# Three 512 KB transfers move from SyncE's list of DMAs to GpSimd's, in a four-layer graph-attention kernel

## The chip, the cores and the metric

One core of a Trainium2 chip. The metric is the device time of one execution in microseconds, the median of several runs. Before the change it is 4594.74 us (three runs, 4589.58 to 4597.59).

## What is computed

Four graph-attention layers follow each other, each with a residual and a layer norm, over a batch of 32 graphs with 512 nodes and 256 features in float32. All graphs share one adjacency matrix.

```python
x = _layernorm(x + _L0_gnn_ref(x, adj, ...))           # MLP 256->512, dense attention, MLP 512->256, masked attention
x = _layernorm(x + _L1_gnn_ref(x, adj, adj[None], ...))  # 8 heads, weighted by a prior, output projection
x = _layernorm(x + _L2_gnn_ref(x, adj, ...))           # 4 heads
x = _layernorm(x + _L3_gnn_ref(x, adj, ...))           # 4 heads

# an attention, as in layer 3 (q is the projected x):
e = e_src[:, :, None, :] + e_dst[:, None, :, :]
e = jnp.where(e >= 0, e, ALPHA * e)
e = jnp.where(mask, e, NEG_INF)
attn = jax.nn.softmax(e, axis=2)
h_prime = jnp.einsum('bijh,bjhd->bihd', attn, q)
```

The kernel counts five attentions, numbered 0 to 4: 0 and 1 belong to the reference's layer 0, and 2, 3 and 4 are its layers 1, 2 and 3.

## The kernel before, in words

One graph is one round. The work of a graph is cut into small steps (`xT.0`, `rest2.3.1`, ...), where the first number of a step is the attention or "layer" it belongs to. Each engine has a list of its steps, written out by hand in `SCHEDULE` (lines 33 to 86), and executes it in order once in each iteration of a loop. A step with `~` works on the graph of one iteration before, `~~` two, `~~~` three. So an iteration holds work of four graphs, and 35 iterations do the 32 graphs: four are written out in front, 28 loop, three drain behind (`whole_iteration`, line 428). The engines share nothing but semaphores: a step waits until a count is reached (`wait_ge`), and a wait holds all that stands behind it in the list of its engine.

The loop's seam is where the lists begin again. The end of the lists is layer 3's start for a graph: VectorE's `norm.2` (line 811) normalises, PE transposes that (`xT.3`, line 1114) and multiplies it with the weights (`h.3`), ScalarE copies the results (line 958) and then the score rows (`rows.3`, line 1008). With the same rows layer 3 goes on at the start of the lists in the next iteration.

The score rows have to be spread over all 128 partitions. SyncE (SP) does that by way of DRAM. `fw.l` (line 548) waits for the rows and writes them to a small DRAM tensor. `f1.l.h` (line 560) waits for that write and for a free one of three buffers, and reads the row of head h back into all partitions (256 KB). ScalarE's `step.l.h` (line 1049, four ACTIVATEs of line 1056) makes a 512 x 512 table of zeros and large values out of it. VectorE's `T.l.h` (line 840) masks it, `N.l.h` (line 846) takes its complement, and PE's `heads` and `heads_n` (line 1203) multiply by it.

SP's list also holds the three large transfers, 512 KB each, and begins with them:

- `load_x` (line 526) reads x of the graph into `x_in` for PE's `xT.0`, and waits until the `xT.0` before is done.
- `load_res` (line 535) reads the same x once more into `xB`, for the residual of `residual1` (line 792). It waits for `residual2` of the graph before (line 899), the last reader of `xB`.
- `store_y` (line 542) writes the output out of `tC`. It waits for `norm.4` (line 811), and `residual3` of layer 3 (line 916) waits for the store before it overwrites `tC`.

GpSimd (POOL) has few steps. `rest2.l.t` (line 594) subtracts two tables and waits for VectorE's `rest1` (line 834). `pT_sum` (line 600) adds four tiles. `rstd.l` (line 588) is a small power between VectorE's `stats` and `norm`. Its `rstd.2` and `rstd.4` stand at the end of its list and `rstd.3` behind the four `rest2.3`.

VectorE's list ends with `~norm.2 ~~stats.4.1 ~~stats.4.2 ~~stats.4.3 ~~norm.4 ~score.3.0 ~rows.3.0` and begins with `~~rows.3.1 ~~score.3.1`. ScalarE's begins with `~h.1.0 ~h.1.1 ~~exps.3 ~h.1.2 ~h.1.3 ~~step.3.0 ~~step.3.1 ~rows.1`.

Of the kernel before, what the change touches and what calls it, by code (L numbers as in the profile page):

```python
# [12 lines left out]
P = 128  # L13
# [18 lines left out]

SCHEDULE = {
    "sync": """
        load_x ~load_res ~~~store_y ~~f1.3.0 ~~f1.3.1 ~~f1.3.2 ~~f1.3.3 ~fw.1 ~f1.1.0 ~~fw.4 ~~f1.4.0 ~~f1.4.1
        ~~f1.4.2 ~fw.2 ~~f1.4.3 ~f1.2.0 fw.0 ~f1.2.1 ~f1.2.2 f1.0.0 ~f1.2.3 ~f1.2.4 ~f1.2.5 ~f1.2.6 ~f1.2.7
        ~fw.3""",
    "tensor": """
# [42 lines left out]
        ~all_v.0 ~all_v.1 ~step.2.4 ~all_v.2 ~all_v.3 ~step.2.5 ~step.2.6 ~~elu.4.0 ~step.2.7 ~~elu.4.1  # L81
        elu.0.0 elu.0.1 elu.0.2 ~oT elu.0.3 mlp2.0 ~xT.3 ~h.3.0 ~h.3.1 mlp2.1 ~h.3.2 ~h.3.3 ~rows.3""",
    "gpsimd": """
        ~~rest2.3.0 ~~rest2.3.1 ~~rest2.3.2 ~~rest2.3.3 ~~rstd.3 ~rstd.1 ~~rest2.4.0 ~~rest2.4.1 ~~rest2.4.2
        ~~rest2.4.3 ~rest2.2.0 ~rest2.2.1 ~rest2.2.2 ~rest2.2.3 pT_sum.0 pT_sum.1 pT_sum.2 ~rstd.2 ~~rstd.4""",
}


# [54 lines left out]
def build_program(nc, x_in, adj, mlp1_w, mlp1_b, mlp2_w, mlp2_b, W_fc, a_fc, W_hand, a_hand,  # L143
# [49 lines left out]
    with ExitStack() as ctx:  # L193
# [70 lines left out]
        L = {l: Layer() for l in HEADS}  # L264
# [159 lines left out]
        def score_columns(l):  # L424
            x, N, H = values(l), WIDTH[l], HEADS[l]
            return x[:, :, N:N + H], x[:, :, N + H:N + 2 * H]

        def whole_iteration(engine, name, steps_of, first):

            mine = [(behind, step, at) for behind, e, step, at in steps if e == name]

            def run(it):
                now = it
                for n, (behind, step, at) in enumerate(mine):
                    if isinstance(it, int):
                        if not 0 <= it - behind < ROUNDS:
                            continue
                    elif n % STEPS_A_REGISTER == 0:  # L440
                        by = n // STEPS_A_REGISTER + 1
                        now = Ahead(engine.snap(it + by), by)
# [40 lines left out]
        def _(sp):  # L483
# [3 lines left out]
                sp.dma_start(dst, src).then_inc(rest_loaded, 16)  # L487
                n_loads[0] += 1

            sp.dma_start(A.x_in[:, :, :], x_in[0:1, :, :].rearrange("o (t p) d -> p (o t) d", p=P)).then_inc(x_loaded.sem, 16)  # L490
            sp.dma_start(w1[:, :, :], mlp1_w.rearrange("(k p) n -> p k n", p=P)).then_inc(w1_loaded, 16)
            sp.dma_start(adj_int.rearrange("p (t n) -> p t n", t=NT),
                         adj.rearrange("(t p) n -> p t n", p=P)).then_inc(adj_loaded, 16)
# [25 lines left out]
            def graph(r):
                at, behind = r  # L520
                if isinstance(at, Ahead):
                    at, behind = at.value, behind + at.by
                return at - behind

            def steps_of(it):
                def load_x(r):
                    if r == (0, 0):
                        return
                    if follows(r):
                        sp.wait_ge(product_done["xT", 0].sem, product_done["xT", 0].upto(r, 0))  # L530
                    sp.nop(nofuse=True)
                    sp.dma_start(A.x_in[:, :, :], x_in[bass.ds(graph(r), 1), :, :].rearrange(
                        "o (t p) d -> p (o t) d", p=P)).then_inc(x_loaded.sem, 16)

                def load_res(r):
                    if follows(r):
                        sp.wait_ge(L[2].t_ready.sem, L[2].t_ready.upto(r, 0))
                    sp.nop(nofuse=True)
                    sp.dma_start(Bs.x[:, :, :], x_in[bass.ds(graph(r), 1), :, :].rearrange(
                        "o (t p) d -> p (o t) d", p=P)).then_inc(res_loaded.sem, 16)  # L540

                def store_y(r):
                    sp.wait_ge(L[4].norm_steps.sem, L[4].norm_steps.upto(r, 14))
                    sp.nop(nofuse=True)
                    sp.dma_start(y_out[bass.ds(graph(r), 1), :, :].rearrange(
                        "o (t p) d -> p (o t) d", p=P), C.t[:, :, :]).then_inc(y_stored.sem, 16)

                def fw(r, l):

                    if l in WIDE:  # L550
                        if follows(r):
                            sp.wait_ge(L[l].col_steps.sem, L[l].col_steps.upto(r, 0))
                    else:
                        if follows(r):
                            sp.wait_ge(L[l].step_ready.sem, L[l].step_ready.upto(r, 0))
                    sp.nop(nofuse=True)
                    sp.wait_ge(L[l].rows_out.sem, L[l].rows_out.upto(r, 1))
                    sp.dma_start(f1_dram[l][:, :], fr[l][0:HEADS[l], :]).then_inc(L[l].f1_written.sem, 16)
# [12 lines left out]
            whole_iteration(sp, "sync", steps_of, {})
            sp.wait_ge(y_stored.sem, 16 * ROUNDS)
# [2 lines left out]
        def _(gp):  # L575
# [710 lines left out]
```

## Time and profile before

| | |
|---|---|
| median of three runs | 4594.74 us |
| the profiled execution: its own time | 4596.06 us |
| the profiled execution: span of the profile | 4594.3 us |
| mean granted TensorE clock | 0.945 of full speed |
| PE, VectorE (DVE), ScalarE (ACT), GpSimd (POOL) busy | 88%, 81%, 57%, 20% of the span |
| DMA queue of SP (q1) | 208.58 MB, 14.3% of 16 engines' span |

The profile is of one execution. Busy time is an engine's instructions, not its waits; register, branch and DMA-issuing instructions are not counted in it. PE is TensorE's matmuls and PEld its weight loads. Rows of a timeline give the start, the time, the engine, the line of the kernel, the operation, output and inputs with their shapes, and the number of instructions merged (x8); a bracket at the end is the idle time of the engine just before, with what ended it. DMA issues stand on the queue of the engine that issues (SPq).

### The profile page before, as it was taken

The numbers are of one execution on the slowest core, as the hardware profiler recorded it, in microseconds if no ns is written. First come the engines' busy times: TensorE is split into PE (matmuls) and PEld (weight loads), VectorE is DVE, ScalarE is ACT, GpSimd is POOL, SyncE is SP. The second block draws the span as 40 slices with busy tenths as digits, with TensorE's granted clock in tenths as the row PEclk, the third lists the DMA queues.
The fourth block names the chain that finished last, engine by engine and source line by source line (L and its number), as shares of the span: only waits on it lengthen the run. The fifth ranks groups of instructions, "written<-read, shape, count | busy, mean of one in ns | idle before, by whom it ended". The sixth has DMA issues, their size and how long they took to land.

```text
span 4594.3 us, 125942 instructions
## 1 busy us (share of the span) xinstructions
PE 4023.2 (88%) x48676; PEld 3115.3 (68%) x48676; DVE 3712.4 (81%) x7308; ACT 2595.9 (57%) x4935; POOL 927.6 (20%) x620
## 2 busy tenths in 40 slices
PE   6898888898888898888898888998888988888964
PEld 4677766677666677666677666777666776666763
DVE  5688878788878798788797788887787888787876
ACT  2556555656555656555565555565556565555552
POOL 0122211212212222212222112222112122122221
PEclk8999999999999999999999999999999999999987
DMA  2111111111111111111111111111111011111110
GB/s 71 43 32 56 56 39 46 57 32 57 52 41 48 55 34 57 48 43 50 52 36 57 43 41 57 42 47 55 41 46 57 32 57 50 43 48 55 34 50 29
DMA packets 145205, 217.07 MB, mean 47 GB/s; under 512 B 17824, under 2 KB 68768, under 8 KB 144608
## 3 DMA queue, kind: packets, MB, share of 16 engines
q1 hardware_dynamic: 143808, 208.58, 14.3%
q8 instruction: 439, 7.19, 0.6%
q14 instruction: 158, 1.29, 0.1%
q10 hardware_dynamic: 800, 0.00, 0.0%
HBM read 190.58 MB, written 17.96 MB: 45 GB/s over the span
## 4 chain that ended last, share of the span: by engine, by line
PE 49%; DVE 21%; issue 11%; DMA 8%; ACT 7%; SPq 2%; DVEq 1%; POOL 0%; ACTq 0%; POOLq 0%
PE bank L1122 27%; PE bank L1203 14%; DMA f_rows<-f_dram 7%; DVE tm L844 5%; ACT tm L1056 4%; PE bank L1114 3%; PE bank L1248 3%; DVE nm L850 3%; DVE regionB L830 2%; DVE zbA L741 2%; PE bank L1231 2%; DVE regionC L837 1%; DVE regionA L732 1%; ACT rows L1008 1%; DVE qB L876 1%
## 5 line engine op out<-in xcount | busy, mean ns | idle before, releaser
L1056 ACT ACTIVATE tm<-f_rows,steep 128x512 bf16<-128x512 f32 x2048 | 1288.1, 709 | 189.4 <-DMA f_rows<-f_dram 135.8
L1203 PE MATMUL bank<-regionC,tm 128*128 128x65 bf16 x12288 | 490.5, 203 | 280.3 <-DVE regionC L837 253.2
L1203 PEld LDWEIGHTS bank<-regionC,tm 128*128 128x128 bf16 x12288 | 459.6, 103 | 295.6 <-issue 288.6
L597 POOL TENSOR_TENSOR regionC<-regionC 128x520 bf16<-128x520 f32 x256 | 391.0, 1547 | 1073.1 <-DVE regionC L837 1073.1
L591 POOL TENSOR_TENSOR rstd<-ve,minus_half 128x4 f32<-128x4 f32 x128 | 141.2, 1103 | 2051.2 <-DVE ve L809 2051.2
L844 DVE TENSOR_TENSOR tm<-tm,maskT 128x2048 bf16<-128x2048 bf16 x256 | 353.5, 1381 | 183.7 <-ACT tm L1056 181.3
L1203 PE MATMUL bank<-regionC,nm 128*128 128x65 bf16 x12288 | 461.4, 196 | 45.3 <-DVE nm L850 45.3
L1122 PE MATMUL bank<-wx,regionA 128*128 128x256 f32 (+1 forms) x2048 | 464.5, 382 | 5.6 <-DVE wx L632 5.6
L1203 PEld LDWEIGHTS bank<-regionC,nm 128*128 128x128 bf16 x12288 | 426.2, 99 | 56.2 <-issue 28.8
L1122 PE MATMUL bank<-regionA 128*128 128x512 f32 x1024 | 461.1, 598 | 0.0
L1203 PEld LDWEIGHTS bank<-regionB,tm 128*128 128x128 bf16 x12288 | 400.7, 97 | 59.4 <-issue 49.8
L1122 PEld LDWEIGHTS bank<-wx,regionA 128*128 128x128 f32 x2048 | 383.9, 190 | 61.7 <-DVE wx L632 6.4
L1203 PE MATMUL bank<-regionB,tm 128*128 128x66 bf16 x12288 | 412.1, 193 | 12.7 <-DVE tm L844 12.7
L844 DVE TENSOR_TENSOR tm<-tm,priorT 128x2048 bf16<-128x2048 bf16 x256 | 353.0, 1379 | 3.3 <-ACT tm L1056 3.3
L1042 ACT ACTIVATE vhC<-hpC 128x512 f32<-128x512 f32 x128 | 79.7, 623 | 455.5 <-DVE hpC L896 455.5
L1122 PEld LDWEIGHTS bank<-regionA 128*128 128x128 f32 x1024 | 190.2, 191 | 216.6 <-issue 216.6
L850 DVE TENSOR_TENSOR nm<-maskT,tm 128x2048 bf16<-128x2048 bf16 x256 | 313.9, 1226 | 1.0
L597 POOL TENSOR_TENSOR regionB<-regionB 128x528 bf16<-128x528 f32 x128 | 236.7, 1868 | 206.3 <-DVE regionB L837 206.3
L1122 PE MATMUL bank<-wx,xTC 128*128 128x264 f32 x1024 | 250.2, 398 | 15.9 <-ACT xTC L958 15.9
L1122 PE MATMUL bank<-hB,regionB 128*128 128x259 f32 x1024 | 239.6, 385 | 3.1 <-DVE regionB L737 3.1
L680 DVE TENSOR_REDUCE mx<-rows 2x1 f32<-2x512 f32 (+2 forms) x160 | 107.8, 674 | 160.8 <-ACT rows L1008 159.8
L1122 PEld LDWEIGHTS bank<-wx,xTC 128*128 128x128 f32 x1024 | 186.4, 192 | 68.8 <-ACT xTC L958 38.7
(152 smaller groups left out, 6968.2 us busy)
## 6 DMA issues: line engine op xcount, KB each, us to landing
f_rows<-f_dram SPq DMA_DIRECT2D x576, 256.0 KB, 3.3
x_in<-in_x_dram SPq DMA_DIRECT2D x32, 512.0 KB, 4.0
xB<-in_x_dram SPq DMA_DIRECT2D x32, 512.0 KB, 5.7
out_dram<-tC SPq DMA_DIRECT2D x32, 512.0 KB, 7.2
w<-in_L_gnn_mlp_w_dram SPq DMA_DIRECT2D x2, 512.0 KB, 7.7
regionC<-in_adj_dram SPq DMA_DIRECT2D x1, 1024.0 KB, 8.2
wx<-in_L_gnn_W_fc_dram SPq DMA_DIRECT2D x1, 1024.0 KB, 9.6
f_dram<-rows SPq DMA_DIRECT2D x64, 2.0 KB
```

The source lines that it names most:

```text
L591: gp.tensor_tensor(ly.rstd[:, :], ly.ve[:, :], minus_half[:, :], ALU.pow).then_inc(ly.rstd_ready.sem, 1)
L597: gp.tensor_tensor(flat(x2, t), flat(x1, t), upper(x1, t), ALU.subtract).then_inc(L[l].rest2_ready.sem, 1)
L680: ins = dve.tensor_reduce(ly.mx[0:2 * H, :], fr[l], AX.X, ALU.max)
L741: dve.reciprocal(A.rden[:, :], bank(("den",))[:, :]).then_inc(rden_ready.sem, 1)
L830: dve.tensor_tensor(x0[:, two, :, a, 0:F], h, x0[:, two, :, a, F:F + 1].broadcast_to([P, 2, H, F]), ALU.mult).then_inc(ly.product_ready.se ...
L844: dve.tensor_tensor(x, x, mask, ALU.min).then_inc(L[l].T_ready.sem, 1)
L850: dve.tensor_tensor(nm[nm_slot[job]][:, :, :].rearrange("p t n -> p (t n)"), maskT[:, :, :].rearrange("p t n -> p (t n)"), tm[tm_slot["T", ...
L1056: act.activation(tm[tm_slot[job]][:, t, :], f1_rows[f1_slot["f1", l, h]][:, :], ACT.Relu, scale=STEEP, bias=L[l].steep[:, t, h:h + 1]).the ...
L1114: last = pe.transpose(out[:, n * P:(n + 1) * P], src[:, t, k * P:(k + 1) * P], ident[:, :])
L1122: last = pe.matmul(out[:, 0:n], lhsT(k), rhs(k), start=(k == 0), stop=(k == K - 1))
L1203: last = pe.matmul(out[:, t * n:(t + 1) * n], w[:, j, t * P:(t + 1) * P], x, start=(t == 0 and j == 0 and part == 0), stop=(t == NT - 1 an ...
L1248: last = pe.matmul(out[:, n * D:(n + 1) * D], Bs.xT[:, k, t * P:(t + 1) * P], woT[:, k, :], start=(k == 0), stop=(k == KD - 1))
```

## The change

The three large transfers leave SP's list, and GpSimd issues them. `load_x` is GpSimd's first step; `store_y` comes behind the four `rest2.3`; `load_res` comes between `rstd.2` and `rstd.4` and has lost its `~`: it is issued at the end of an iteration for the graph of this iteration, where it was issued near the start of the next. What each waits for is the same. The read of the first x, which SP issued ahead of its other loads, is GpSimd's too. SP keeps the weights' loads at the start, `fw` and `f1`.

```diff
 SCHEDULE = {
     "sync": """
-        load_x ~load_res ~~~store_y ~~f1.3.0 ~~f1.3.1 ~~f1.3.2 ~~f1.3.3 ~fw.1 ~f1.1.0 ~~fw.4 ~~f1.4.0 ~~f1.4.1
+        ~~f1.3.0 ~~f1.3.1 ~~f1.3.2 ~~f1.3.3 ~fw.1 ~f1.1.0 ~~fw.4 ~~f1.4.0 ~~f1.4.1
         ~~f1.4.2 ~fw.2 ~~f1.4.3 ~f1.2.0 fw.0 ~f1.2.1 ~f1.2.2 f1.0.0 ~f1.2.3 ~f1.2.4 ~f1.2.5 ~f1.2.6 ~f1.2.7
         ~fw.3""",
...
     "gpsimd": """
-        ~~rest2.3.0 ~~rest2.3.1 ~~rest2.3.2 ~~rest2.3.3 ~~rstd.3 ~rstd.1 ~~rest2.4.0 ~~rest2.4.1 ~~rest2.4.2
-        ~~rest2.4.3 ~rest2.2.0 ~rest2.2.1 ~rest2.2.2 ~rest2.2.3 pT_sum.0 pT_sum.1 pT_sum.2 ~rstd.2 ~~rstd.4""",
+        load_x ~~rest2.3.0 ~~rest2.3.1 ~~rest2.3.2 ~~rest2.3.3 ~~~store_y ~~rstd.3 ~rstd.1 ~~rest2.4.0 ~~rest2.4.1
+        ~~rest2.4.2 ~~rest2.4.3 ~rest2.2.0 ~rest2.2.1 ~rest2.2.2 ~rest2.2.3 pT_sum.0 pT_sum.1 pT_sum.2 ~rstd.2
+        load_res ~~rstd.4""",
 }
...
-            sp.dma_start(A.x_in[:, :, :], x_in[0:1, :, :].rearrange("o (t p) d -> p (o t) d", p=P)).then_inc(x_loaded.sem, 16)
...
-                def load_x(r):
-                    if r == (0, 0):
-                        return
-                    if follows(r):
-                        sp.wait_ge(product_done["xT", 0].sem, product_done["xT", 0].upto(r, 0))
-                    sp.nop(nofuse=True)
-                    sp.dma_start(A.x_in[:, :, :], x_in[bass.ds(graph(r), 1), :, :].rearrange(
-                        "o (t p) d -> p (o t) d", p=P)).then_inc(x_loaded.sem, 16)
...
+                def load_x(r):
+                    if follows(r):
+                        gp.wait_ge(product_done["xT", 0].sem, product_done["xT", 0].upto(r, 0))
+                    gp.nop(nofuse=True)
+                    gp.dma_start(A.x_in[:, :, :], x_in[bass.ds(graph(r), 1), :, :].rearrange(
+                        "o (t p) d -> p (o t) d", p=P)).then_inc(x_loaded.sem, 16)
...
```

`load_res` and `store_y` move in the same way, with `gp` in the place of `sp`.

## Rows read from the trace of the kernel before

**Rows 1.** The page, chain that ended last: share of the span by engine

```profile
PE 49%; DVE 21%; issue 11%; DMA 8%; ACT 7%; SPq 2%; DVEq 1%; POOL 0%; ACTq 0%; POOLq 0%
```

**Rows 2.** Timeline of SP's DMA issues at the seam, from 2140 us

```profile
2145.74 0.26 SPq L558 DMA_DIRECT2D f_dram<-rows  x1
2146.72 0.39 SPq L532 DMA_DIRECT2D x_in<-in_x_dram  x1
...
2148.82 10.35 SPq L566 DMA_DIRECT2D f_rows<-f_dram  x4
```

**Rows 3.** ScalarE: timeline at the first, a middle and the last seam; line 1056

```profile
213.92 5.01 ACT L1056 ACTIVATE tm<-f_rows,steep 128x512 bf16<-128x512 f32 x8 [2.96 <-DMA f_rows<-f_dram]
...
2151.42 0.39 ACT L958 ACTIVATE hB<-bank 128x258 f32<-128x258 f32 x1 [0.48 <-PE bank L1122]
2156.21 5.01 ACT L1056 ACTIVATE tm<-f_rows,steep 128x512 bf16<-128x512 f32 x8 [4.41 <-DMA f_rows<-f_dram]
...
4381.35 5.01 ACT L1056 ACTIVATE tm<-f_rows,steep 128x512 bf16<-128x512 f32 x8 [4.55 <-DMA f_rows<-f_dram]
...
  DMA f_rows<-f_dram: 135.8, 64
```

**Rows 4.** Timeline of VectorE and of PE behind ScalarE's stop

```profile
2158.80 1.23 DVE L844 TENSOR_TENSOR tm<-tm,maskT 128x2048 bf16<-128x2048 bf16 x1 [5.09 <-ACT tm L1056]
...
2161.32 3.68 PE L1203 MATMUL bank<-regionC,tm 128*128 128x65 bf16 x64 [8.87 <-DVE regionC L837]
```

**Rows 5.** Timeline of SP and ScalarE in the drain of the loop

```profile
4505.10 0.39 SPq L545 DMA_DIRECT2D out_dram<-tC  x1
4506.14 6.99 SPq L566 DMA_DIRECT2D f_rows<-f_dram  x4
4548.81 0.26 SPq L558 DMA_DIRECT2D f_dram<-rows  x1
4550.20 6.22 SPq L566 DMA_DIRECT2D f_rows<-f_dram  x4
...
4510.18 9.91 ACT L1056 ACTIVATE tm<-f_rows,steep 128x512 bf16<-128x512 f32 x16 [3.25 <-issue]
...
4553.47 9.91 ACT L1056 ACTIVATE tm<-f_rows,steep 128x512 bf16<-128x512 f32 x16 [2.48 <-DMA f_rows<-f_dram]
```

**Rows 6.** Timeline of GpSimd around the seam

```profile
2135.50 1.02 POOL L591 TENSOR_TENSOR rstd<-ve,minus_half 128x4 f32<-128x4 f32 x1 [31.86 <-DVE ve L809]
2139.36 1.01 POOL L591 TENSOR_TENSOR rstd<-ve,minus_half 128x4 f32<-128x4 f32 x1 [2.84 <-DVE ve L809]
...
2161.26 4.12 POOL L597 TENSOR_TENSOR regionC<-regionC 128x520 bf16<-128x520 f32 x2 [5.41 <-DVE regionC L837]
```

**Rows 7.** The page, DMA issues: count, KB each, median us from issue to landing

```profile
xB<-in_x_dram SPq DMA_DIRECT2D x32, 512.0 KB, 5.7
out_dram<-tC SPq DMA_DIRECT2D x32, 512.0 KB, 7.2
```

**Rows 8.** Timeline of VectorE and of PE in front of the seam

```profile
2136.63 1.38 DVE L819 TENSOR_SCALAR xC<-tB,mv,rstd 128x256 f32<-128x256 f32 x4 [1.21 <-POOL rstd L591]
...
2140.40 1.38 DVE L819 TENSOR_SCALAR tC<-tC,mv,rstd 128x256 f32<-128x256 f32 x4 [1.12 <-POOL rstd L591]
2144.41 0.17 DVE L708 TENSOR_SCALAR steep<-hC 128x16 f32<-128x16 f32 x1 [2.63 <-ACT hC L958]
...
2138.80 1.04 PE L1114 MATMUL bank<-ident,xC 128*128 128x128 f32 x8
```

**Rows 9.** Timeline of VectorE, the overwriting of tC behind the seam

```profile
2182.04 0.68 DVE L916 SCALAR_TENSOR_TENSOR tC<-hpC,xC 128x512 f32<-128x512 f32 x1
```

**Rows 10.** Timeline of PE at the start of the program

```profile
24.20 16.13 PE L1122 MATMUL bank<-wx,regionA 128*128 128x256 f32 x64 [5.55 <-DVE wx L632]
```

**Rows 11.** Groups of VectorE's instructions, shapes apart: count, busy us, mean ns

```profile
L708 DVE TENSOR_SCALAR steep<-hB 128x32 f32<-128x32 f32 x32 | 31.9, 998 | 0.0
```

**Rows 12.** Timeline of PE, later matmuls of line 1203

```profile
2169.55 1.13 PE L1203 MATMUL bank<-regionC,tm 128*128 128x65 bf16 x32
```

More of the change, by code:

```diff
@@ L426, in score_columns, with graph @@
             return x[:, :, N:N + H], x[:, :, N + H:N + 2 * H]
+        def graph(r):
+            at, behind = r
+            if isinstance(at, Ahead):
+                at, behind = at.value, behind + at.by
+            return at - behind
         def whole_iteration(engine, name, steps_of, first):
@@ L517, in _ @@
             assert n_loads[0] == N_REST - 1
[L519 to L523, printed above, removed]
-            def steps_of(it):
-                def load_x(r):
-                    if r == (0, 0):
-                        return
-                    if follows(r):
-                        sp.wait_ge(product_done["xT", 0].sem, product_done["xT", 0].upto(r, 0))
-                    sp.nop(nofuse=True)
-                    sp.dma_start(A.x_in[:, :, :], x_in[bass.ds(graph(r), 1), :, :].rearrange(
-                        "o (t p) d -> p (o t) d", p=P)).then_inc(x_loaded.sem, 16)
[L535 to L546, printed above, removed]
+            def steps_of(it):
                 def fw(r, l):
@@ L567, in f1 @@
                         L[l].f1_loaded[h].sem, 16)
-                return {"load_x": load_x, "load_res": load_res, "store_y": store_y, "fw": fw, "f1": f1}
+                return {"fw": fw, "f1": f1}
             whole_iteration(sp, "sync", steps_of, {})
@@ L587, in steps_of, with load_res, store_y @@
             def steps_of(it):
+                def load_x(r):
[4 more added lines that the diff above has]
+                        "o (t p) d -> p (o t) d", p=P)).then_inc(x_loaded.sem, 16)
+                def load_res(r):
+                    if follows(r):
+                        gp.wait_ge(L[2].t_ready.sem, L[2].t_ready.upto(r, 0))
+                    gp.nop(nofuse=True)
+                    gp.dma_start(Bs.x[:, :, :], x_in[bass.ds(graph(r), 1), :, :].rearrange(
+                        "o (t p) d -> p (o t) d", p=P)).then_inc(res_loaded.sem, 16)
+                def store_y(r):
+                    gp.wait_ge(L[4].norm_steps.sem, L[4].norm_steps.upto(r, 14))
+                    gp.nop(nofuse=True)
+                    gp.dma_start(y_out[bass.ds(graph(r), 1), :, :].rearrange(
+                        "o (t p) d -> p (o t) d", p=P), C.t[:, :, :]).then_inc(y_stored.sem, 16)
                 def rstd(r, l):
@@ L608, in pT_sum @@
                                      ALU.add).then_inc(pT_summed.sem, 1)
-                return {"rstd": rstd, "rest2": rest2, "pT_sum": pT_sum}
+                return {"rstd": rstd, "rest2": rest2, "pT_sum": pT_sum,
+                        "load_x": load_x, "load_res": load_res, "store_y": store_y}
             whole_iteration(gp, "gpsimd", steps_of, {})
```

## The prediction

> **What bounds the kernel now.** I read the page's chain first: besides TensorE's 49% and VectorE's 21% it gives 8% of the span to DMA [rows 1]. PE is the busiest engine, but in these 8% it waits with everybody else. The place is the seam between two iterations of the loop. I follow one seam, at 2145 us, and the others repeat it.
>
> SP's own timeline comes next [rows 2]. At 2145.74 SP writes layer 3's score rows to DRAM (fw.3). Then its list has the three big transfers, load_x, load_res and store_y, 512 KB each; only the first of the three issues is shown, the others follow at 0.72 us. Only behind them, at 2148.82, comes f1.3.0, which reads the first row back, broadcast to 128 partitions. All these use one queue. ScalarE's timeline shows the other end [rows 3]: its last copy ends at 2151.42 + 0.39 = 2151.81, then it stands still 4.41 us until f1.3.0 has landed, at 2156.21. So f1.3.0 takes 7.39 us from issue to use. VectorE waits for the steps that ScalarE makes of that row (5.09 us idle) and PE for VectorE (8.87 us) [rows 4]: no engine has other work there, so a microsecond saved at f1.3.0 is one saved in the iteration.
>
> How much that is over the span: ScalarE waits for such rows 64 times, 135.8 us in all. 31 of the stops are f1.3.0's, one at each seam from the first to the last shown (2.96 and 4.55 us) [rows 3]; added up they make 108.8 us, 3.5 us each. The other 33 (27.0 us) are nearly all f1.4.0's, with nothing large in front of them, and the change leaves them.
>
> **What the change does at the seam.** The drain of the loop has f1 reads with nothing in front [rows 5]: fw at 4548.81, f1 at 4550.20, used at 4553.47. So 1.39 us pass from one issue to the other (the read waits for the write) and 3.27 us from issue to use. Put into the seam: issue at 2145.74 + 1.39 = 2147.13, landing at 2150.40. That is 1.69 us from the three issues taken out (the 2.1 us between 2146.72 and 2148.82, less what the wait for fw's write takes back) and 7.39 - 3.27 = 4.12 us from the queue being empty, 5.81 us together. ScalarE uses only 4.41 of them, as it is not free before 2151.81: the next thing late is its copy of h.1.3, which hangs on PE. 1.41 us stay as a margin here, and more where the stop is shorter.
>
> **A transfer still running beside f1.3.0** is the first unknown cost. load_x is first on GpSimd's list, behind rstd.4, which ends at 2140.37 [rows 6]; its own wait (xT.0 of the graph before) was met some 100 us earlier. The other bound is again in the drain: a read that had one 512 KB store 1.04 us in front of it took from 4506.14 to 4510.18, 4.04 us instead of 3.27 (the profile names no releaser for that stop; I read it as the transfer) [rows 5]. One neighbour costs 0.77 us, inside the margin. I take zero, but leave 3 us over the span for seams where the margin is too small.
>
> **GpSimd's three issues.** No row shows a DMA issued by GpSimd. Below stands SP's issue, 0.39 us [rows 2]; the nearest rows on the engine itself are rstd, 1.01 us for almost no data, and rest2, up to 2.06 us beside VectorE [rows 6]; above stands a whole transfer of xB, 5.7 us from issue to landing [rows 7]. I take 1.0 to 2.1 us, since it is an instruction of this engine, and keep 0.4 and 5.7 as ends. Now each place:
> - load_res stands between rstd.2 and rstd.4. Its wait (residual2 of the graph before) is met before rstd.2 can start, so nothing behind it is held by that. GpSimd is idle there from 2136.52 to 2139.36, 2.84 us [rows 6], and norm.4, which waits for rstd.4, ends at 2141.78, 2.63 us before VectorE's next instruction [rows 8]. So 5.5 us are free: cost nothing, 0.2 us a seam at the upper end.
> - load_x: behind it on GpSimd comes rest2.3.0, which needs layer 3's products and so cannot start before the rows that fw.3 writes at 2145.74 are there [rows 2]. From 2140.37 that is 5.4 us at least. Cost nothing.
> - store_y goes behind rest2.3.3, which ends at 2165.38 [rows 6]. With 2.1 us of issue and 7.2 us of transfer [rows 7] it is stored by 2174.7. VectorE overwrites tC at 2182.04 [rows 9]. All this moves forward by the same 4.4 us: 7 us of cover. Behind it GpSimd has rstd.3, which waits for that same overwriting. Cost nothing.
> - At the end the last store is issued by GpSimd: 1 us once. At the start x lands later, behind GpSimd's constants; PE has 5.55 us of idle in front of layer 0's products there, waiting for VectorE's weights [rows 10]. Cost nothing, 2 us if that cover were gone.
>
> **The sum:** 4596.1 us of the profiled run, less 108.8, plus 3 for the seams with too small a margin, plus 1 for the last store: 4491 us. The profiled run is 1.3 us above the median of 4594.7, which changes nothing. I count faster or slower from 0.2% (9 us), about the spread of the three runs shown.
>
> **VectorE beside GpSimd: the cost that could turn it round.** norm.2 runs on VectorE at 2136.63 to 2138.01, just as load_res would now be issued, and xT.3 waits for it on PE at 2138.80: 0.79 us of cover [rows 8]. The trace shows that the two engines hinder each other: the small TENSOR_SCALAR of line 708 takes 0.17 us with GpSimd idle [rows 8] and 1.00 us beside rest2 [rows 11], 0.82 us more. norm.2 is four TENSOR_SCALARs. If none is held, nothing; if one is, 0.82 - 0.79, still nothing; if all four are, 3.3 - 0.8 = 2.5 us a seam, 77 us. I take nothing, since norm.2 starts at once on rstd.2 while GpSimd has still to fetch its waits and the issue. The Trainium skill (SBUF — State Buffer, section SBUF: two separate sides) says that descriptors of a GpSimd DMA are written by that engine and cannot be while a VectorE instruction holds the port pair that both share; by it load_res would be the one that waits, which is free here. The same page (Who interferes with whom) adds that whichever starts first holds the pair for its whole instruction, which is the danger if load_res gets in first; no row here shows it for a DMA.
>
> **Rivals.**
> - *The bytes stay in front* (chance 0.14). If load_x and load_res from GpSimd come so late or so slowly that they still share the DMA engines with f1.3.0, only the issue time is saved: 1.69 x 31 = 52 us, 4544 us. For it: load_x comes last in front of the seam. Against it: load_res can start 9 us earlier than now, load_x 5 us, store_y leaves the seam, and one neighbour cost only 0.77 us. The Trainium skill's DMA: Bandwidth & Descriptors (Issuing engines are not separate DMA queues) says just this: DMAs of all issuers end on the same 16 engines and interleave, and a second issuer saves only issue time. It holds for bytes moved at the same moment; here the moment changes too.
> - *norm.2 held four times* (0.08): 4491 + 77 = 4568 us.
> - *Slower* (0.13): load_res needs GpSimd as long as a transfer of xB takes, 5.7 us, and norm.2 stands behind all of it: 5.7 - 0.79 = 4.9 us a seam, 152 us against the 105 gained, 4643 us. It decides from 4.2 us of holding on. For it: the held TENSOR_SCALAR of line 708. Against it: no GpSimd row is over 2.2 us.
> - *Faster still* (0.05): after its idle time PE runs 64 matmuls in 3.68 us where 32 take 1.13 at the higher of its two clock levels [rows 4, 12], 1.4 us lost a seam. If the shorter idle time kept the clock up, up to 43 us more: 4448 us.
>
> **How the numbers follow.** The forecast has 0.60, and its own range is 4475 to 4510. The range reaches from 4455 to 4570, from part of the clock's gain to norm.2 held four times. Between that and the slower rival lie outcomes within 0.2%, 0.05 taken from the two. So faster 0.83, same 0.05, slower 0.12.
>
> **What would show it.** Right: in SP's timeline f1.3.0 follows fw.3 by some 1.4 us, ScalarE's stops at line 1056 fall from 135.8 to some 30 us, PE's idle time at the seam from 7 to 9 us to some 4, and norm.2 keeps its 1.4 us. Wrong: norm.2 longer or starting later, rstd.4 late behind load_res by more than 5 us, VectorE's line 916 waiting for the store, or f1.3.0 still landing 7 us after its issue.

## The result and the profile after

The changed kernel takes 4512.35 us (median of four runs, 4507.61 to 4516.24) against 4595.23 us for the kernel before, measured beside it: a ratio of 0.9821, 95% interval 0.9804 to 0.9838, 83 us less. The profiled execution took 4507.61 us with a span of 4506.0 us. The forecast was 4491 us: the side and the mechanism are right, the gain is a fifth smaller than the 105 us of the sum. That lies 2 us above the range of the forecast itself (4475 to 4510) and inside the whole range (4455 to 4570).

From the page of the changed kernel: the DMA queues (packets, MB, share), the chain by engine, and the DMA issues (KB each, median us to landing).

```profile
q1 hardware_dynamic: 93120, 158.25, 11.1%
q0 software_dynamic: 13824, 50.34, 3.3%
...
PE 56%; DVE 20%; issue 12%; ACT 7%; DMA 4%; DVEq 1%; ACTq 0%; POOL 0%; SPq 0%; POOLq 0%
...
f_rows<-f_dram SPq DMA_DIRECT2D x576, 256.0 KB, 3.2
...
xB<-in_x_dram POOLq DMA_DIRECT2D x32, 512.0 KB, 4.4
out_dram<-tC POOLq DMA_DIRECT2D x32, 512.0 KB, 3.4
```

DMA's share of the chain fell from 8% [rows 1] to 4%. The 50 MB of the three transfers now run on a queue of their own, and xB and the output land in 4.4 and 3.4 us instead of 5.7 and 7.2 [rows 7].

What ScalarE waited for DMA at its steps (line 1056) in the changed kernel, us and times, where the kernel before had 135.8 us and 64 stops [rows 3]:

```profile
  DMA f_rows<-f_dram: 32.8, 38
```

The 27 stops at the seams inside the loop are gone. Of the 38 that are left, four are f1.3.0's, 3.7 us together, at seams of the unrolled iterations, where ScalarE is free some 3.5 us earlier than in the loop; the others (29.1 us) are nearly all f1.4.0's, as before.

Timelines of the changed kernel: GpSimd and VectorE ahead of a seam, then SP, ScalarE, VectorE, PE and GpSimd at it, the counterpart of [rows 2 to 4], and from 2388.48 on VectorE, GpSimd and PE two seams later.

```profile
2097.28 0.80 POOL L578 DMA_DIRECT2D xB<-in_x_dram  x1
...
2101.50 0.79 POOL L571 DMA_DIRECT2D x_in<-in_x_dram  x1
...
2097.44 1.70 DVE L819 TENSOR_SCALAR xC<-tB,mv,rstd 128x256 f32<-128x256 f32 x4 [1.21 <-POOL rstd L590]
...
2106.55 0.26 SPq L537 DMA_DIRECT2D f_dram<-rows  x1
2107.94 9.67 SPq L545 DMA_DIRECT2D f_rows<-f_dram  x4
...
2114.38 0.39 ACT L958 ACTIVATE hB<-bank 128x258 f32<-128x258 f32 x1 [1.33 <-PE bank L1122]
2114.67 5.00 ACT L1056 ACTIVATE tm<-f_rows,steep 128x512 bf16<-128x512 f32 x8
...
2117.24 1.22 DVE L844 TENSOR_TENSOR tm<-tm,maskT 128x2048 bf16<-128x2048 bf16 x1 [2.37 <-ACT tm L1056]
...
2110.54 3.81 PE L1122 MATMUL bank<-wx,xTA 128*128 128x258 f32 x8
...
2119.77 3.68 PE L1203 MATMUL bank<-regionC,tm 128*128 128x65 bf16 x64 [3.93 <-DVE regionC L837]
...
2114.96 2.06 POOL L596 TENSOR_TENSOR regionC<-regionC 128x520 bf16<-128x520 f32 x2 [12.68 <-DVE regionC L837]
...
2123.77 0.78 POOL L584 DMA_DIRECT2D out_dram<-tC  x1
...
2388.48 1.64 DVE L844 TENSOR_TENSOR tm<-tm,maskT 128x2048 bf16<-128x2048 bf16 x1 [0.58 <-ACT tm L1056]
2390.04 2.08 DVE L837 TENSOR_TENSOR regionC<-regionC 128x1040 f32<-128x1040 f32 x1
...
2387.99 3.04 POOL L596 TENSOR_TENSOR regionC<-regionC 128x520 bf16<-128x520 f32 x2 [12.52 <-DVE regionC L837]
...
2383.57 2.01 PE L1122 MATMUL bank<-wx,xTA 128*128 128x258 f32 x8
...
2392.27 3.68 PE L1203 MATMUL bank<-regionC,tm 128*128 128x65 bf16 x64 [5.62 <-DVE regionC L837]
```

Read it from SP downwards. f1.3.0 follows fw.3 by 1.39 us, where it took 3.08 [rows 2]. ScalarE goes from its last copy (2114.38) straight into step.3.0 (2114.67), without a stop. VectorE's wait for ScalarE is 2.37 us, PE's wait for VectorE 3.93 us; they were 5.09 and 8.87 [rows 4]. Over the whole span PE's wait for VectorE at this place (us, times, longest), before and then changed:

```profile
PE bank L1203 <- DVE regionC L837: 253.2, 32, 9.7
```

```profile
PE bank L1203 <- DVE regionC L837: 152.7, 32, 8.9
```

One seam isn't the mean. So I took the 24 middle seams of each kernel and put each one's events in us behind the start of VectorE's reduction of layer 3's rows (line 680), which the change does not move. The tables below hold the means of these. A ratio is always to the kernel before as measured beside that kernel (medians of 4595.23 to 4600.68 us).

### The profile page after: what moved, and what is told of

Read it like the earlier page. It is cut to its first block, busy times and chain, and to the rows that moved or that the text cites. A ratio compares the mean times of both kernels' runs of the same rounds, so it can differ in the third digit from the quotient of the medians.

```text
span 4506.0 us, 125858 instructions
## 1 busy us (share of the span) xinstructions
PE 4033.0 (90%) x48676; PEld 3126.9 (69%) x48676; DVE 3726.4 (83%) x7308; ACT 2593.2 (58%) x4935; POOL 1002.5 (22%) x716
## 3 DMA queue, kind: packets, MB, share of 16 engines
q8 instruction: 441, 7.23, 0.6%
## 4 chain that ended last, share of the span: by engine, by line
PE 56%; DVE 20%; issue 12%; ACT 7%; DMA 4%; DVEq 1%; ACTq 0%; POOL 0%; SPq 0%; POOLq 0%
PE bank L1122 31%; PE bank L1203 16%; DVE tm L844 5%; ACT tm L1056 3%; PE bank L1114 3%; PE bank L1248 3%; DVE nm L850 2%; DMA f_rows<-f_dram 2%; DVE regionB L830 2%; PE bank L1231 2%; DVE zbA L741 2%; DVE regionC L837 2%; DVE regionA L732 1%; DVE qB L876 1%; ACT rows L1008 1%
## 5 line engine op out<-in xcount | busy, mean ns | idle before, releaser
L1203 PE MATMUL bank<-regionC,tm 128*128 128x65 bf16 x12288 | 493.1, 203 | 178.1 <-DVE regionC L837 152.7
L1203 PE MATMUL bank<-regionB,tm 128*128 128x66 bf16 x12288 | 412.1, 193 | 12.4 <-DVE tm L844 12.4
```

The lines of the kernel that those rows point to most:

```text
L1203: last = pe.matmul(out[:, t * n:(t + 1) * n], w[:, j, t * P:(t + 1) * P], x, start=(t == 0 and j == 0 and part == 0), stop=(t == NT - 1 an ...
```

## The experiments

Of a long line of a list an edit shows only the part that changes.

### Who issues, how many bytes, how long an issue takes

**sp_late**, an edit of the kernel before: SP keeps the three transfers, but later in its list.

```
-        load_x ~load_res ~~~store_y ~~f1.3.0 ~~f1.3.1 ~~f1.3.2 ~~f1.3.3
+        ~~f1.3.0 ~~f1.3.1 ~~f1.3.2 load_x ~load_res ~~~store_y ~~f1.3.3
```

> The kernel before, with SP still issuing all three transfers, but behind f1.3.2 instead of ahead of f1.3.0. Theory A (only the place in front of f1.3.0 cost time, not who issues): f1.3.0 follows fw.3 by 1.4 us and lands 3.2 us later as in the changed kernel, the three transfers are all in time (x has some 20 us until xT.0, y some 25 until VectorE overwrites tC), so the time is that of the changed kernel, 4500 to 4525 us. Rival B (a separate issuer is needed, because on SP the bytes then stand in front of f1.3.3, fw.1 and f1.1.0): step.3.1 to step.3.3 or VectorE's line 703 wait for rows instead, 1 to 2 us a seam, 4545 to 4575 us.

**pool_seam**, an edit of the changed kernel: GpSimd issues all three, at the seam.

```
-        load_x ~~rest2.3.0 ~~rest2.3.1 ~~rest2.3.2 ~~rest2.3.3 ~~~store_y
+        load_x ~load_res ~~~store_y ~~rest2.3.0 ~~rest2.3.1 ~~rest2.3.2 ~~rest2.3.3
...
-        load_res ~~rstd.4
+        ~~rstd.4
...
+                    if not isinstance(r[0], int):
+                        gp.wait_ge(L[3].rows_out.sem, L[3].rows_out.upto((r[0], 2), 1))
```

> The changed kernel, but GpSimd issues all three transfers at the seam itself, starting when layer 3's rows are out, as SP did: the issue time is off SP, the bytes are still in front of or beside f1.3.0. Theory A (the bytes decide, whoever issues them): f1.3.0 is issued at 1.4 us behind fw.3 as in the changed kernel but lands some 7 us later, 8.5 to 9 us behind the rows' reduction where ScalarE is free at 7.3, so 1.2 to 1.7 us a seam come back: 4550 to 4565 us. Rival B (GpSimd's queue is apart from SP's, so f1.3.0 is not held): f1.3.0 lands 3.2 us after its issue, 4505 to 4525 us.

**few_bytes**, an edit of the kernel before: the three issues stay on SP, in front.

```
+                def part(r, x):
+                    return x if isinstance(r[0], int) else x[:, 0:1, 0:64]
...
-                    sp.dma_start(A.x_in[:, :, :], x_in[...]).then_inc(x_loaded.sem, 16)
+                    sp.dma_start(part(r, A.x_in[:, :, :]), part(r, x_in[...])).then_inc(x_loaded.sem, 16)
```

(the same for the other two)

> The kernel before with the three transfers at their old place on SP, but in the loop each moves 1/16 of its bytes (32 KB instead of 512 KB); the rest of x, of the residual's x and of the output isn't moved. Theory A (bytes, not issue time, made the stop): f1.3.0 is issued at 3.1 us as before and lands some 3.3 us later, at 6.4, just ahead of ScalarE's being free at 7.0 to 7.3, so that the stop is gone in most seams: 4510 to 4535 us. Rival B (the issue time on SP is the larger part): f1.3.0 still lands at 9 us or later and the time is 4560 us or more.

**x_on_sp**, an edit of the changed kernel.

```
-        ~~f1.3.0 ~~f1.3.1 ~~f1.3.2 ~~f1.3.3
+        load_x ~~f1.3.0 ~~f1.3.1 ~~f1.3.2 ~~f1.3.3
...
-        load_x ~~rest2.3.0
+        ~~rest2.3.0
```

> The changed kernel, with load_x alone given back to SP, in front of f1.3.0; load_res and store_y stay with GpSimd. Theory A (one transfer of 512 KB in front fits into the margin, as the prediction took it): f1.3.0 is issued at 1.4 to 1.8 us and lands at 5.3 to 6.3, ahead of ScalarE's 7.3, and the time stays within 8 us of the changed kernel, 4504 to 4520 us. Rival B (each transfer in front costs its share of the 5.6 us): f1.3.0 lands a third of the way back or more, f1.3.1 with it, and the time is 4530 us or more.

Means of 24 seams (us behind the reduction), and the whole kernel:

| | before | changed | sp_late | pool_seam | few_bytes | x_on_sp |
|---|---|---|---|---|---|---|
| f1.3.0 issued | 3.07 | 1.50 | 1.48 | 1.48 | 2.93 | 1.63 |
| f1.3.0 landed | 10.32 | 4.71 | 4.81 | 7.42 | 6.36 | 6.05 |
| f1.3.2 landed | 11.62 | 7.44 | 8.05 | 12.54 | 8.62 | 8.69 |
| ScalarE free | 7.01 | 7.30 | 7.23 | 7.26 | 7.18 | 7.30 |
| step.3.0 starts | 10.42 | 7.30 | 7.23 | 7.69 | 7.24 | 7.33 |
| heads.3.0.0 starts | 15.53 | 12.70 | 12.60 | 12.85 | 12.62 | 12.69 |
| xT.0 starts | 29.97 | 27.18 | 27.12 | 27.77 | 27.06 | 27.06 |
| one iteration | 139.07 | 136.40 | 136.38 | 137.00 | 136.24 | 136.24 |
| kernel, median | 4595.23 | 4512.35 | 4510.88 | 4526.04 | 4518.30 | 4531.51 |
| ratio to before | 1 | 0.9821 | 0.9810 | 0.9837 | 0.9828 | 0.9858 |
| its interval | | 0.9804 to 0.9838 | 0.9796 to 0.9823 | 0.9824 to 0.9851 | 0.9815 to 0.9842 | 0.9843 to 0.9874 |

*sp_late* gives the changed kernel's time, as theory A had it: who issues does not matter, the place in front of f1.3.0 does. The three issues stand behind the first three reads in SP's timeline, and nobody waits for what they carry:

```profile
2109.86 1.31 SPq L566 DMA_DIRECT2D f_rows<-f_dram  x3
2111.51 0.39 SPq L532 DMA_DIRECT2D x_in<-in_x_dram  x1
```

*pool_seam* lies between its two theories. SP's, GpSimd's and ScalarE's timelines at one of its seams:

```profile
2114.59 0.26 SPq L537 DMA_DIRECT2D f_dram<-rows  x1
2116.04 9.11 SPq L545 DMA_DIRECT2D f_rows<-f_dram  x4
...
2115.36 0.80 POOL L573 DMA_DIRECT2D x_in<-in_x_dram  x1 [6.13 <-ACT rows L1010]
...
2116.90 0.76 POOL L586 DMA_DIRECT2D out_dram<-tC  x1
...
2122.18 5.01 ACT L1058 ACTIVATE tm<-f_rows,steep 128x512 bf16<-128x512 f32 x8 [1.41 <-DMA f_rows<-f_dram]
```

f1.3.0 is issued at the usual 1.45 us behind fw.3, beside the three issues of the other engine. Over the seams it takes 7.42 - 1.48 = 5.94 us to land, against 3.21 in the changed kernel. So a queue of its own does not shield it. The Trainium skill says so (DMA: Bandwidth & Descriptors, section Issuing engines are not separate DMA queues): DMAs of all issuers run on the same 16 engines and interleave, and another issuer saves only issue time. The trace agrees, with 2.7 us of delay. But only 0.43 us of stop comes of it, since most of the delay falls into the time before ScalarE is free, and heads.3.0.0 is only 0.15 us later. Another 0.44 us is lost behind it, up to xT.0. ScalarE's next stops are as large: f1.3.1 stops it in 8 of the 24 seams, 9.2 us in all, and f1.3.2, which lands 5 us later than in the changed kernel, in 2 (1.7 us); in the changed kernel neither does.

*few_bytes* is the counterpart: the issues stay, the bytes go, and f1.3.0 lands at 6.36, before ScalarE is free, as theory A had it. The loop is as fast as in the changed kernel. (Outside the middle of the loop it is some 10 us slower; the unrolled iterations still move everything.) So issue time and bytes, 1.6 and 4.0 us of the landing, do not add up in the time, as only 3.4 of the 5.6 us were needed: without the bytes alone the stop ends, and without the issues alone, in pool_seam, f1.3.0 lands 2.9 us earlier and 0.43 us of the stop stay.

*x_on_sp* came out as its rival B said, at 4531 us, yet for another reason. In the loop it is theory A: f1.3.0 lands 1.3 us later, the iteration isn't longer. The time went at the start, where my edit put the first load of x behind SP's loads of the weights. PE's timeline at the start, of x_on_sp and then of the changed kernel (there with layer 0's products, too):

```profile
35.66 1.94 PE L1114 MATMUL bank<-ident,x_in 128*128 128x128 f32 x8 [35.66 <-DMA x_in<-in_x_dram]
```

```profile
11.03 1.94 PE L1114 MATMUL bank<-ident,x_in 128*128 128x128 f32 x8 [11.03 <-DMA x_in<-in_x_dram]
...
24.99 14.13 PE L1122 MATMUL bank<-wx,regionA 128*128 128x256 f32 x64 [2.07 <-DVE wx L632]
```

24.6 us later at the start, less 0.16 x 31 = 5 us in the loop, is the 19 us between the two medians. In the loop one transfer of 512 KB in front is free.

### Where the rest of the gain went

In the middle of the loop ScalarE's stop was 10.42 - 7.01 = 3.41 us, and the iteration became 2.67 us shorter. The first table has the 0.74 us in three parts: ScalarE is free 0.29 us later (so step.3.0 moved by 3.12), heads.3.0.0 moved by 2.83 only (another 0.29), the iteration by 2.67 (0.16). All edits here are of the changed kernel, but for before_h_end.

**step_first**

```
-        ~h.1.0 ~h.1.1 ~~exps.3 ~h.1.2 ~h.1.3 ~~step.3.0 ~~step.3.1
+        ~h.1.0 ~h.1.1 ~~exps.3 ~~step.3.0 ~h.1.2 ~h.1.3 ~~step.3.1
```

> The changed kernel, with step.3.0 moved ahead of the copies of h.1.2 and h.1.3 on ScalarE. Theory A (with f1.3.0 landed at 4.7 us, the copy of h.1.3, which hangs on PE, is what holds step.3.0 and what ate the rest of the predicted gain): step.3.0 starts at 4.8 to 5.0 us behind the reduction instead of 7.3, T.3.0 takes up VectorE's idle 2.4 us and starts at 7.5 to 8.2 instead of 9.9, heads.3.0.0 at 10.5 to 11 instead of 12.7: 1.7 to 2.2 us a seam, 4445 to 4465 us. Rival B (T.3.0 and rest1.3.1 beside GpSimd's rest2, or rows.1 late behind the copies, set the end): heads.3.0.0 moves by less than 0.5 us and the time stays at 4495 to 4520 us.

**rest2_late**

```
-                    gp.wait_ge(L[l].rest1_ready.sem, L[l].rest1_ready.upto(r, t // 2 + 1))
+                    gp.wait_ge(L[l].rest1_ready.sem, L[l].rest1_ready.upto(r, 2 if l == 3 else t // 2 + 1))
```

> The changed kernel, but GpSimd's rest2.3.0 and rest2.3.1 wait for both of VectorE's rest1.3 instead of the first, so that T.3.0 and rest1.3.1 no longer run beside them. Theory A (their overlap is a part of what is missing from the predicted gain): T.3.0 falls from 1.42 to 1.22 us and rest1.3.1 from 1.34 to 1.23, heads.3.0.0 starts 0.3 us earlier and the time falls by 6 to 12 us, to 4500 to 4506 us. Rival B (the overlap only moves on to T.3.1, N.3.0 and T.3.2, which then are late, or PE is the bound behind heads.3.0.0 anyway): within 5 us of the changed kernel or slower, 4507 to 4525 us.

**h_end**, and **before_h_end** with the same edit of the kernel before; PE's list, then ScalarE's:

```
-        ~~score.3 ~h.1.2 ~h.1.3 ~rows.1
+        ~~score.3 ~rows.1
...
-        ~rows.3 h.1.0 h.1.1
+        ~rows.3 h.1.0 h.1.1 h.1.2 h.1.3
...
-        ~h.1.0 ~h.1.1 ~~exps.3 ~h.1.2 ~h.1.3 ~~step.3.0
+        ~h.1.0 ~h.1.1 ~h.1.2 ~h.1.3 ~~exps.3 ~~step.3.0
```

> The changed kernel, with PE's products h.1.2 and h.1.3 moved ahead of the loop's edge and their copies on ScalarE ahead of exps.3, so that neither step.3.0 nor step.3.1 hangs on them. Theory A (the place of h.1.3 in front of step.3.0 is what ate the rest of the gain, and step_first won little only because step.3.1 stayed behind the copies): step.3.0 starts at 4.8 us, step.3.1 at 7.4, heads.3.0.0 at 10.5 to 11.2 instead of 12.7, h.1.2 and h.1.3 take 1.9 us of PE at its higher clock instead of 3.8: 1.0 to 1.8 us a seam, 4455 to 4480 us. Rival B (PE's clock takes it back: after the idle time at the seam PE runs at the lower level until some 17 us behind the reduction, so that an earlier start of heads.3.0.0 is an earlier start at half speed): 0.3 to 0.7 us a seam, 4490 to 4503 us.

> The kernel before (SP issues the three transfers in front of f1.3.0), with the edit of h_end. Theory A (in the kernel before f1.3.0's landing at 10.3 us sets the seam and h.1.3 doesn't): step.3.0 still starts at 10.3 to 10.5 us and the time stays within 12 us of the kernel before, 4585 to 4605 us. Rival B (the work that PE does at the lower clock at the seam counts by itself): 1 us a seam or more is won, 4570 us or less.

**h_end_rest2_late** has both edits, and **h_end_rest2_late_swap** one more:

```
-        ~~heads_n.3.0.1 ~~heads_n.3.1.0 ~~heads_n.3.1.1
+        ~~heads_n.3.1.0 ~~heads_n.3.0.1 ~~heads_n.3.1.1
```

> The two edits of h_end and rest2_late together. If both theories A hold, another 0.3 us a seam below h_end: 9 us less than it. If the overlap of rest2 with VectorE costs nothing, the same as h_end within 5 us.

> h_end_rest2_late with heads_n.3.0.1 behind heads_n.3.1.0 on PE, so that the products that need rest2 come one place later. Theory A (the wait for rest2, 1.3 us a seam, is what keeps h_end_rest2_late from its gain): the wait falls to 0.3 us or less and 0.6 to 1.0 us a seam are won, 4475 to 4487 us. Rival B (VectorE's N.3.1 is late instead, or the clock takes it back): 4497 to 4510 us.

Means of 24 seams again; in brackets what the instruction took:

| | changed | step_first | rest2_late | h_end | h_end_rest2_late | ..._swap |
|---|---|---|---|---|---|---|
| ScalarE starts step.3.0 | 7.30 | 4.84 | 6.80 | 5.13 | 5.15 | 5.08 |
| T.3.0 | 9.88 (1.42) | 7.94 (1.22) | 9.37 (1.23) | 8.41 (1.22) | 8.36 (1.22) | 8.15 (1.22) |
| rest1.3.1 | 11.22 (1.34) | 9.07 (1.95) | 10.52 (1.23) | 9.55 (2.05) | 9.50 (1.23) | 9.29 (1.23) |
| T.3.1 | 12.56 (1.22) | 10.98 (2.03) | 11.82 (1.23) | 11.52 (2.03) | 10.66 (1.22) | 10.46 (1.22) |
| heads.3.0.0 starts | 12.70 | 11.17 | 11.90 | 11.75 | 10.88 | 10.67 |
| xT.0 starts | 27.18 | 26.76 | 28.01 | 27.19 | 26.83 | 26.35 |
| one iteration | 136.40 | 136.04 | 137.29 | 136.29 | 136.00 | 135.84 |
| kernel, median | 4512.35 | 4504.22 | 4533.21 | 4514.37 | 4505.81 | 4500.62 |
| ratio to before | 0.9821 | 0.9794 | 0.9853 | 0.9809 | 0.9798 | 0.9792 |
| its interval | 0.9804 to 0.9838 | 0.9780 to 0.9807 | 0.9837 to 0.9868 | 0.9795 to 0.9824 | 0.9784 to 0.9811 | 0.9779 to 0.9806 |

*step_first* missed theory A's time and lies in rival B's range, but not by its condition: step.3.0 does start 2.5 us earlier and heads.3.0.0 1.5 us earlier, so the copy of h.1.3 did hold them. The iteration got only 0.36 us of it. VectorE, GpSimd and PE at one seam of it:

```profile
2113.63 1.22 DVE L844 TENSOR_TENSOR tm<-tm,maskT 128x2048 bf16<-128x2048 bf16 x1
2114.76 2.10 DVE L837 TENSOR_TENSOR regionC<-regionC 128x1040 f32<-128x1040 f32 x1
2116.78 2.07 DVE L844 TENSOR_TENSOR tm<-tm,maskT 128x2048 bf16<-128x2048 bf16 x1
...
2113.80 7.95 POOL L596 TENSOR_TENSOR regionC<-regionC 128x520 bf16<-128x520 f32 x4 [12.52 <-DVE regionC L837]
...
2117.00 3.92 PE L1203 MATMUL bank<-regionC,tm 128*128 128x65 bf16 x64 [2.58 <-DVE regionC L837]
```

rest1.3.1 and T.3.1 now run beside GpSimd's rest2 and take 2.1 us each instead of 1.2. And PE, having started earlier, stays longer at its lower level. Windows of step_first from the start of heads.3.0.0 on, then of the changed kernel, around h.1.2 and h.1.3 at two seams and from the start of heads.3.0.0 on (the columns: window, its length, busy us of PE, PEld, DVE, ACT and POOL, granted clock, DMA share, GB/s):

```profile
2117.00:2121.00 4.00, 3.86 (x64) 3.54 (x64) 3.94 (x5) 4.00 (x7) 4.00 (x3) 0.50 0.19 70
2121.00:2125.20 4.20, 4.19 (x69) 4.17 (x70) 4.20 (x6) 0.88 (x2) 1.48 (x2) 0.50 0.36 125
```

```profile
2110.05:2114.75 4.70, 4.30 (x10) 2.99 (x10) 3.96 (x8) 1.26 (x6) 0.00 (x0) 0.50 0.34 128
...
2383.40:2386.00 2.60, 2.18 (x10) 1.59 (x10) 2.18 (x6) 1.28 (x6) 0.00 (x0) 1.00 0.70 243
...
2119.75:2123.55 3.80, 3.78 (x66) 3.71 (x66) 3.74 (x5) 3.77 (x7) 3.80 (x2) 0.51 0.18 58
2123.55:2126.00 2.45, 2.40 (x67) 2.26 (x68) 2.45 (x3) 1.76 (x3) 1.00 (x2) 1.00 0.47 158
```

In the changed kernel the granted clock is back at 1.00 (2.4 GHz) after the first 64 products; in step_first it is 0.50 (1.2 GHz) for 8 us.

*rest2_late* shows the price of the overlap and why it stands there. T.3.0 and rest1.3.1 fall to 1.23 us each, and from step.3.0 to heads.3.0.0 it takes 5.10 us instead of 5.40: 0.30 us, as expected. But rest2 ends later, and PE's heads_n.3.0.1 waits for it. A new row among PE's waits (us, times, longest):

```profile
PE bank L1203 <- POOL regionC L596: 46.1, 32, 1.7
```

PE loses 1.4 us a seam there for the 0.3 won; the iteration is 0.89 us longer and the kernel 21 us slower than the changed one. Rival B was right on the side, but the time lies above its range, and what is late is not VectorE: PE waits for rest2 itself.

*h_end* has the same time as the changed kernel within the intervals, though step.3.0 starts 2.2 us earlier: rest1.3.1 and T.3.1 stretch to 2.0 us, as in step_first, so that heads.3.0.0 starts only 0.95 us earlier, and behind it this is lost again, up to xT.0. The time lies above the ranges of both theories. A part is what rival B named: from heads.3.0.0 to xT.0 the granted clock is at the lower level for 6.0 us on average, as in step_first, and in the changed kernel for 4.7. The rest I have not divided. *before_h_end* (4605.26 us, ratio 1.0014, interval 1.0005 to 1.0024) is the control. Its ScalarE stops, where the kernel before has 135.8 us:

```profile
  DMA f_rows<-f_dram: 189.1, 62
```

ScalarE is free 2.2 us earlier and waits that much longer for f1.3.0, which still lands at 10.3 us: theory A. *h_end_rest2_late* takes 8.6 us less than h_end, the 9 us expected if the overlap costs what rest2_late showed. It has rest2_late's wait, too; its PE waits, and then those of its *swap*:

```profile
PE bank L1203 <- DVE nm L850: 47.6, 33, 14.1
PE bank L1203 <- POOL regionC L596: 43.2, 32, 1.7
```

```profile
PE bank L1203 <- DVE nm L850: 77.1, 91, 13.9
```

In the swap the wait for rest2 is gone and most of it has turned into waiting for VectorE's N steps (line 850): 5 us won, the range that its rival B gave. This is the lowest median, 4500.62 us, 0.3% below the changed kernel's; as the two intervals touch, that is not clear of the noise.

### PE's idle time and its clock

**clock_fill**

```
-                    for t in range(NT):
+                    for t in [*range(NT)] * (4 if l == 1 else 1):
                         last = pe.transpose(out[0:2 * H, t * P:(t + 1) * P], x[:, t, N:N + 2 * H], ident[:, :])
```

> The changed kernel, with PE's four transposes of rows.1 done four times over (the same values into the same bank), which fills 3.0 of the 3.9 us that PE otherwise stands idle ahead of heads.3.0.0. Theory A (heads.3.0.0 and heads.3.1.0 run at the lower clock level because PE idles in front of them): the clock is back at the higher level earlier, the two take 2.0 to 3.0 us instead of 3.6, and 0.5 to 1.2 us a seam are won: 4475 to 4498 us. Rival B (the clock doesn't come back sooner, or VectorE's T and N set the pace behind heads.3.0.0): within 6 us of the changed kernel, 4506 to 4520 us.

**fill_in_loop**

```
-                    for t in range(NT):
+                    for t in [*range(NT)] * (4 if l == 1 and not isinstance(r[0], int) else 1):
```

> clock_fill, with the repeated transposes in the loop's body alone and not in the unrolled iterations in front of it, so that the loop's first instruction stands where it stands in the changed kernel. Theory A (clock_fill lost its 3 us a seam because its 12 added instructions for each unrolled iteration moved the loop's start, and PE ran out of fetched instructions in the middle of h.1.2): the stall on issue in h.1.2 is gone, ScalarE is free at 7.3 us again, and the time is 4520 us or less; of this, 4475 to 4498 us if the fuller PE also brings its clock back sooner, 4500 to 4520 us if not. Rival B (the stall comes with the added instructions, wherever they stand, or with the repeated transposes themselves): PE stands again 2 to 3 us in h.1.2 and the time is 4575 us or more.

clock_fill took 4592.86 us (0.9991, 0.9982 to 1.0000): the whole gain was gone, for a reason that neither theory had. PE's timeline at a seam of it, and a row of its waits:

```profile
2141.15 0.70 PE L1122 MATMUL bank<-wx,xTA 128*128 128x258 f32 x2
2144.13 2.74 PE L1122 MATMUL bank<-wx,xTA 128*128 128x258 f32 x6 [2.27 <-issue]
```

```profile
PE bank L1122 <- issue: 74.8, 28, 3.4
```

In the middle of h.1.2 PE stands 2 to 3 us with nothing to wait for, and everything behind it is 3 us late. The repeated transposes come after this place; what they moved is the place of the loop in PE's program. fill_in_loop has them in the loop alone and takes 4512.46 us (0.9817, 0.9802 to 0.9832); the row reads

```profile
PE bank L1122 <- issue: 0.8, 1, 0.8
```

as in the changed kernel. So theory A holds for the stall. On the second question the time is the same, though the granted clock's mean over the span rose from 0.950 to 0.963 and ScalarE is free at 6.86 instead of 7.30. These means mix two kinds of seams. Here is a window of the first kind, from the copy of h.1.2 to heads.3.0.0, then one of the second kind, a seam later, from just behind the start of heads.3.0.0 on; and VectorE's timeline at the first:

```profile
2382.40:2388.70 6.30, 1.92 (x17) 1.30 (x18) 5.72 (x6) 6.25 (x12) 3.12 (x3) 1.00 0.13 44
```

```profile
2525.50:2532.30 6.80, 6.70 (x121) 6.37 (x118) 6.74 (x8) 5.15 (x9) 4.41 (x3) 0.54 0.36 118
```

```profile
2384.89 1.65 DVE L844 TENSOR_TENSOR tm<-tm,maskT 128x2048 bf16<-128x2048 bf16 x1 [0.57 <-ACT tm L1056]
2386.45 2.08 DVE L837 TENSOR_TENSOR regionC<-regionC 128x1040 f32<-128x1040 f32 x1
```

In 11 of the 24 seams the clock stays up until heads.3.0.0 and ScalarE is free by 6.3 us. T.3.0 and rest1.3.1 then take 3.7 us instead of 2.45, beside rest2, and heads.3.0.0 starts at 12.3 to 12.4, only 0.3 to 0.4 us earlier than the changed kernel's mean. But xT.0 starts at 26.4, 0.8 us earlier, and the iteration takes 135.75 us instead of 136.40. In the other 13 ScalarE is free at 7.6 us, xT.0 starts at 27.9 and the iteration takes 137.0: in 8 of them the clock falls again behind the start of heads.3.0.0 and stays at the lower level for 6.8 us (0.54 in the second window), against 3.4 us in the first kind. So a seam in which the clock stays up is shorter by 0.65 us; the filling got this in fewer than half of the seams, and the others lost about as much. Why the two kinds alternate no run here shows.

## Why the prediction was right, and where not

- **The bound and the place: right.** The stops inside the loop are gone. PE's wait for VectorE at the seam fell from 253.2 to 152.7 us in 32 times, 7.9 to 4.8 us each (forecast: to some 4).
- **f1.3.0's landing: right.** Forecast 5.81 us earlier (1.69 of issue, 4.12 of bytes); measured 10.32 - 4.71 = 5.61 (1.57 and 4.04). The margin was larger than the 1.41 us of the one seam: 2.6 us on average. The 3 us set aside for seams with too small a margin were needed: 3.7 us of stops stayed, at four seams of the unrolled iterations.
- **GpSimd's issues: cheaper than taken.** 0.75 to 0.91 us against 1.0 to 2.1, inside the ends. That load_res costs nothing held, but not for the reason given, that norm.2 starts while GpSimd has still to fetch the issue: in all 24 seams the issue starts 0.15 us ahead of norm.2. norm.2 starts as before and is 0.08 us longer in 21 seams and 0.32 in 3 (on average 1.49 instead of 1.38). The cover of 0.79 us took that, and xT.3 starts unchanged; norm.4 ends 0.2 us later, into 2.2 us of idle time. load_x and the store cost nothing. From the last seam to the end it is 1.1 us longer (forecast 1). At the start x lands 5.7 us later and PE's idle time in front of layer 0's products shrinks from 5.55 [rows 10] to 2.07 us: hidden, as forecast.
- **The step that failed** is "no engine has other work there, so a microsecond saved at f1.3.0 is one saved in the iteration". It made 105 us of the stops; 83 came. Of 3.41 us a seam, 0.74 stay out, 23 us over 31 seams. First 0.29: ScalarE is free later, because PE runs h.1.2 and h.1.3 at its lower clock level in more seams (3.81 us for 8 products at 2110.54, where the windows of the changed kernel show a granted clock of 0.50, against 2.01 at 2383.57, at 1.00; on average the two span 3.2 us, before 2.9; ScalarE is free by 6.3 us in 3 of 24 seams, before in 7). I had named h.1.3 as next late, and taken its time from a seam of the early kind. Second 0.29: T.3.0 and rest1.3.1, 1.22 and 1.23 us in the kernel before, take 1.42 and 1.34, because they now lie beside rest2.3.0 and rest2.3.1, as at 2388.48 and 2390.04 in the timelines of the changed kernel. The stop had kept VectorE and GpSimd apart: GpSimd did have other work there. Third 0.16, behind heads.3.0.0; how that divides among PE's clock, VectorE and rest2 I have not separated. Taken seam by seam, the shortfall sits where h.1.3 is late: in the changed kernel an iteration takes 135.7 us from the 3 early seams on, 3.4 us less than the mean before, and 136.5 from the 21 others; in the kernel before, where f1.3.0 landed later still, the two kinds differ by little (138.9 and 139.2). Three seams are few, but fill_in_loop's 11 early ones give the same 135.75.
- **Rivals.** "The bytes stay in front" would have been 4544 us; with the bytes really kept at the seam pool_seam took 4526, since a late f1.3.0 costs only what lies behind ScalarE's being free. "norm.2 held" and "slower" did not occur. (One argument against "slower" was misread: GpSimd does have a row over 2.2 us before, 2.64 for a pT_sum; it is still under the 4.2 that would decide.) "Faster still: PE's clock" gave little (mean granted clock 0.945 before, 0.950 after), since in 21 of the 24 seams h.1.2 and h.1.3 run partly or wholly at the lower level; what the higher one is worth there, fill_in_loop's two kinds of seams show: 0.65 us an iteration, 20 us over 31 seams.

## What to carry to other kernels

A stop's length is only the upper bound of what its removal gives: list for every engine, the off-path ones too, what it does during the stop, since this is what the released work will run beside. What mattered was the place in the queue in front of the one small transfer that is awaited; another engine wasn't needed, and moving the big ones three places down in the same list gave the same time. When an experiment adds instructions to a program with a loop, look first at where its engine stands on "issue" behind the jump. And before an unchanged mean is read as no effect, look at the iterations one by one: here two kinds, one faster and one slower, cancelled.

## What the runs showed of the hardware

- **Behind the loop's jump PE can stand still with nothing to wait for**: 12 more transposes in each unrolled iteration gave stalls of 2 to 3 us in h.1.2, 74.8 us in all; the same ones in the loop alone gave none. The Trainium skill (Runtime: NRT & Kernel Launch, section Instruction fetch mechanics) says that a taken branch to a place outside what is loaded makes the engine wait until that is fetched. The rows agree in kind, as the stall comes and goes with the place of the loop; that PE stands there for a fetch, and how much is fetched at a time, no run here shows.
- **VectorE beside GpSimd**: TENSOR_TENSORs of 1.22 and 1.23 us took 1.64 and 2.08 beside rest2, and rest2.3.0 and rest2.3.1 took 3.04 us together (2.06 where VectorE idles, at 2114.96 in the changed kernel). The Trainium skill (SBUF — State Buffer, section Who interferes with whom) has it that a VectorE instruction with two SBUF inputs contends with a GpSimd one that reads SBUF; the trace agrees, with 0.4 and 0.85 us.
- **A plain DMA issue on GpSimd takes it 0.75 to 0.91 us**, twice SP's 0.39 [rows 2], and held VectorE by 0.3 us at most where the two met: norm.2 at 2097.44, just behind load_res's issue at 2097.28, took 1.70 us instead of 1.38 [rows 8].
